# Moving a quantized activation's transposition from DMA transposes to VectorE block transposes, with three norm buffers instead of two

## The diff under test

- The DMA transposes are gone. Each normed block of 128 tokens is transposed on VectorE in squares of 32 by 32, and 16 plain DMA transfers a superblock put the squares where `raw` has them. The tokens of a superblock thereby stand in another order on the free axis; `x1l` and the output are read and written in that order, by four transfers of 32 partitions each instead of one.
- For the first superblock this is done in tiles 2 and 3 of stage 1 (`round_block`: clamp, shift, transpose on VectorE, then 32 small transfers into DRAM, and one load of `raw` later). For the others, `xqs` is loaded as it stands at the superblock's second group, VectorE clamps eight pieces, ScalarE subtracts the offset from each, and VectorE transposes it, one piece in each group (for superblock 1, two transposes and two subtractions a group); the 16 transfers go out in groups 12 and 13 (for superblock 1 all in group 13). The differences `tt` are formed two a group in the last two groups of the superblock before (for superblock 1 in group 15 and in its own first one) instead of one a group.
- `x1st` and `t16` have three buffers each instead of two, up to the last two tiles of stage 1.
- The squares run between the gates instead of ahead of them; the weight's activation stands one gate later.
- The reload of `w1w` is in another order, and its last six transfers wait for groups of stage 2.

```diff
+def ring(b):
+    return (b % 3, b // 3) if b < B3 else (b % 2, (B3 + 2 - b % 2) // 3 + (b - B3) // 2)
...
-    x1st = [sb(f"x1st{i}", [128, D], BF16, ACT0 + 86016 + i * 2048) for i in range(2)]
-    t16 = [sb(f"t16_{i}", [128, D], F16, ACT0 + 90112 + i * 2048) for i in range(2)]
+    x1st = [sb(f"x1st{i}", [128, D], BF16, (ACT0 + 86016, ACT0 + 88064, SL + 30720)[i]) for i in range(3)]
+    t16 = [sb(f"t16_{i}", [128, D], F16, (ACT0 + 90112, ACT0 + 92160, SL + 32768)[i]) for i in range(3)]
...
+            def round_block(b):
+
+                tb = t16[ring(b)[0]]
+                E.wait_ge(sem["t16v"], b + 1)
+                E.tensor_scalar(out=tb[:], in0=tb[:], scalar1=FOFF - 128.0, scalar2=FOFF + 127.0,
+                                op0=ALU.max, op1=ALU.min).then_inc(sem["rk0"], 1)
+                E.wait_ge(sem["rk0"], b + 1)
+                E.tensor_scalar(out=tb[:], in0=tb[:], scalar1=FOFF, scalar2=None,
+                                op0=ALU.subtract, op1=ALU.bypass).then_inc(sem["rq0"], 1)
+                E.wait_ge(sem["rq0"], b + 1)
+                E.transpose(ht[b // 4][:, :, b % 4, :], tb.rearrange("p (f j) -> p f j", f=32)
+                            ).then_inc(sem["tp0"], 1)
...
+                for i in range(8):
+
+                    if n < NB and s + 1 < NS and g == (9 + i // 2 if s == 0 else 4 + i):
...
+                        E.wait_ge(sem["rs"], 8 * s + i + 1)
+                        E.transpose(ttg[(s + 1) % 2][:, :, i, :],
+                                    rawg[(s + 1) % 2][:, i, :].rearrange("p (f j) -> p f j", f=32)
+                                    ).then_inc(sem["tp"], 1)
+                for i in range(8):
+                    if n < NB and s + 1 < NS and g == (4 if s == 0 else 3) + i:
...
+                        E.tensor_scalar(out=rawg[(s + 1) % 2][:, i, :], in0=rawg[(s + 1) % 2][:, i, :],
+                                        scalar1=FOFF - 128.0, scalar2=FOFF + 127.0,
+                                        op0=ALU.max, op1=ALU.min).then_inc(sem["rk"], 1)
...
+                    s1 = 1 if n in (NG - 1, NG) else s + 1
+                    if n < NB and s1 < NS and n == (NG - 1 + i // 2 if s1 == 1 else NG * s1 - 2 + i // 2):
+                        rw, tw = raw[s1 % 2], tt[s1 % 2]
+                        E.wait_ge(sem[f"d_rg{s1 % 2}"], regrouped(s1))
...
+                    if 0 <= t - 1 < NT - 1 and e < 4:
+
+                        b = 4 * (t - 1) + e
+                        E.wait_ge(sem["r1v"], 2 * b + 2)
+                        if b >= 1:
+                            E.wait_ge(sem["sqv"], b)
+                        E.activation(out=sq[:], in_=r1[b % 4][:], func=AF.Square,
+                                     accum_out=ssq[:, (t - 1) % 2, e:e + 1]).then_inc(sem["sqv"], 1)
...
+                for c in range(8):
+
+                    if n < NB and s + 1 < NS and g == (8 + c // 2 if s == 0 else 3 + c):
+                        E.wait_ge(sem["rk"], 8 * s + c + 1)
+                        E.activation(out=rawg[(s + 1) % 2][:, c, :], in_=rawg[(s + 1) % 2][:, c, :],
+                                     func=AF.Identity, bias=c_sub[:]).then_inc(sem["rs"], 1)
...
-                E.dma_start(out=out_g[n], in_=r2[n % 3][:]).then_inc(sem[f"d_out{n % 3}"], 16)
+                for q in range(4):
+                    E.dma_start(out=out_g[n // 4, n % 4, q], in_=r2[n % 3][q * 32:(q + 1) * 32]
+                                ).then_inc(sem[f"d_out{n % 3}"], 16)
...
-                    for i in range(2):
-                        E.wait_ge(sem[f"d_xqs{i}"], 16 * 4)
-                    for hf in range(2):
-                        E.dma_start_transpose(out=raw[0][:, hf], in_=xqs[hf * 512:(hf + 1) * 512, :]
-                                              ).then_inc(sem["d_raw0"], 16)
+                    E.wait_ge(sem["d_xq00"], 256)
+                    E.wait_ge(sem["d_xq01"], 256)
+                    E.dma_start(out=raw[0][:], in_=xq0[:]).then_inc(sem["d_raw0"], 16)
...
-                    for hf in range(2):
-                        r0 = (s + 1) * 1024 + hf * 512
-                        E.dma_start_transpose(out=raw[(s + 1) % 2][:, hf], in_=xqs[r0:r0 + 512, :]
-                                              ).then_inc(sem[f"d_raw{(s + 1) % 2}"], 16)
...
+                    E.dma_start(out=rawg[(s + 1) % 2], in_=xqs[(s + 1) * 1024:(s + 2) * 1024, :]
+                                .rearrange("(g p) e -> p g e", p=128)).then_inc(sem[f"d_raw{(s + 1) % 2}"], 16)
+                if s + 1 < NS and g in ((13,) if s == 0 else (12, 13)):
+
+                    E.wait_ge(sem["tp"], 8 * (s + 1))
+                    for tb in (range(4) if s == 0 else (0, 1) if g == 12 else (2, 3)):
+                        for q in range(4):
+                            c0 = (tb % 2) * 256
+                            E.dma_start(out=raw[(s + 1) % 2][q * 32:(q + 1) * 32, tb // 2, :, c0:c0 + 256],
+                                        in_=ttg[(s + 1) % 2][tb * 32:(tb + 1) * 32].rearrange(
+                                            "p (k q) g j -> p q k (g j)", q=4)[:, q]
+                                        ).then_inc(sem[f"d_rg{(s + 1) % 2}"], 16)
```

More of the change, by code:

```diff
@@ L32, with stored, storedq, prior @@
 SLOT = 7168
+B3 = 4 * (NT - 2)
+def ring(b):
+    return (b % 3, b // 3) if b < B3 else (b % 2, (B3 + 2 - b % 2) // 3 + (b - B3) // 2)
+def stored(n, i):
+    return 16 * sum(1 for b in range(n) if ring(b)[0] == i)
+def storedq(n, i):
+    return 16 * sum(1 for b in range(8, n) if ring(b)[0] == i)
+def prior(b):
+    return max([c for c in range(b) if ring(c)[0] == ring(b)[0]], default=-1)
+def regrouped(s):
+    return 256 * ((s + 1) // 2)
 A11, A12, A22, S1, S2, S3, S4 = range(7)
@@ L61, in build_nc @@
     CONST = 16512
-    W = CONST + 1280
+    W = CONST + 1312
     ACT0 = W + NG * SLOT
@@ L82, in build_nc @@
     c_off = sb("c_off", [128, 1], F32, CONST + 544)
+    c_sub = sb("c_sub", [128, 1], F32, CONST + 1280)
     qc16 = sb("qc16", [128, 32], F16, CONST + 576)
@@ L105, in build_nc @@
     wg = sb("wg", [128, DC, D], BF16, ACT0 + 16384)
-    r1 = [sb(f"r1_{i}", [128, D], F32, ACT0 + 32768 + i * 4096) for i in range(4)]
-    xt = [sb(f"xt{i}", [128, D], F32, ACT0 + 49152 + i * 4096) for i in range(3)]
-    zt = [sb(f"zt{i}", [128, TA], F32, ACT0 + 61440 + i * 2048) for i in range(2)]
+    r1 = [sb(f"r1_{i}", [128, D], F32, ACT0 + 49152 + i * 4096) for i in range(4)]
+    xt = [sb(f"xt{i}", [128, D], F32, ACT0 + 32768 + i * 4096) for i in range(3)]
+    zt = [sb(f"zt{i}", [128, TA], F32, ACT0 + 45056 + i * 2048) for i in range(2)]
     w1f = sb("w1f", [128, 4, 512], F32, ACT0 + 65536)
@@ L130, in build_nc @@
     assert W + 2 * SLOT + 16384 + 4096 <= SL
+    ht = [sb(f"ht{i}", [128, 32, 4, 32], F16, W + 26624 + i * 8192) for i in range(2)]
     raw = [sb(f"raw{i}", [128, 2, DC, TA], F16, ACT0 + i * 32768) for i in range(2)]
@@ L147, in build_nc @@
     b2r = sb("b2r", [128, D], BF16, ACT0 + 94208)
-    x1s_g = x1s.rearrange("(n b p) e -> n p b e", p=128, b=2)
-    out_g = out_d.rearrange("(n b p) e -> n p b e", p=128, b=2)
+    x1s_g = x1s.rearrange("(s b g t j) e -> s t g j b e", b=2, g=4, t=4, j=32)
+    out_g = out_d.rearrange("(s b g t j) e -> s t g j b e", b=2, g=4, t=4, j=32)
+    rawg = [r.rearrange("p a k c -> p (a k c)").rearrange("p (g e) -> p g e", g=8) for r in raw]
+    ttg = [r.rearrange("p a k c -> p (a k c)").rearrange("p (f g j) -> p f g j", f=32, g=8) for r in tt]
     def halves(bank):
@@ L301, in _ @@
                     X, Y, Z = ps[n % 2], ps[6 + n % 2], ps[5 - n % 2]
-                    if g == 0:
-                        E.wait_ge(sem["rq"], 4 * s + 1)
+                    if n == 0:
+                        E.wait_ge(sem["d_raw0"], 16)
+                    elif g == 0:
+                        E.wait_ge(sem[f"d_rg{s % 2}"], regrouped(s))
                     if s == 0 and g >= RES:
@@ L434, in _ @@
             E.memset(c_eps[:], EPS)
+            E.memset(c_sub[:], -FOFF)
             E.memset(c_off[:], FOFF).then_inc(sem["const"], 1)
@@ L522, in _ @@
                                 E.wait_ge(sem["d_w1s"], 16 * (g - RES))
+                            if g == 3:
+                                E.wait_ge(sem["d_xq00"], 256)
+                            if g == 4:
+                                E.wait_ge(sem["d_xq00"], 256)
+                                E.wait_ge(sem["d_xq01"], 256)
                             E.tensor_scalar(out=wd[:, 0:3, :], in0=w1h[:, 0:3, :], scalar1=FOFF,
@@ L556, in _ @@
                                         op0=ALU.mult, op1=ALU.bypass).then_inc(sem["hbv"], 1)
[L557 to L570, removed]
+                    if v in (0, 1) and j in (3, 5, 7):
+                        round_block(4 * v + j // 2 - 1)
                     if t == NT and j == 4:
                         E.wait_ge(sem["g_mm"], 8 * NT)
-                        E.wait_ge(sem["rq"], 4)
+                        E.wait_ge(sem["d_raw0"], 16)
```

(105 more changed lines are left out.)

15 lines of the change are left out of this document (8 added, 7 removed).

## What the kernel has to compute

```python
# stage 1
ug = jnp.einsum('bld,ed->ble', x, W_in)
u, gate = jnp.split(ug, 2, axis=-1)
...
_, hs = jax.lax.scan(step, h0, xs)
y = jnp.einsum('bln,dn->bld', hs, W_C)
z = y * jax.nn.silu(gate) + x * D
x1 = _layernorm(x + jnp.einsum('bld,ed->ble', z, W_out))
# stage 2
xq = clip(round(x1 * 16), -128, 127) / 16
h = relu(fixed_quant(jnp.einsum('bsi,oi->bso', xq, wq) + bq))
# stage 3
out = _layernorm(x1 + jnp.einsum('bsi,oi->bso', hq, w2q) + b2q)
```

## Baseline

| what | value |
|---|---|
| three runs | 2251.44, 2256.23 and 2329.19 us, median 2256.23 us |
| profiled execution, its own time | 2241.62 us |
| profiled execution, span of its slowest core (core 4) | 2240.1 us |
| span of the 8 cores | 2221.8 to 2240.1 us |
| TensorE matmul busy | 2115.9 us, 94% of the span |
| VectorE busy | 1413.0 us, 63% |
| ScalarE busy | 877.0 us, 39% |
| stages on the slowest core | stage 1 to about 645 us, stage 2 to about 1455 us, then stage 3 |

### One profiled run, no edit

How to read it: one execution, slowest core, us unless ns; L and a number is a source line. 1 busy time by engine, 2 the same in 40 slices (tenths; PEclk the granted TensorE clock), 3 DMA queues, 4 the chain that set the end, 5 groups by cost and what they waited for, 6 DMA issues and landing times.

```text
span 2240.1 us, 31053 instructions; the slowest of 8 cores (2221.8 to 2240.1 us)
## 1 busy us (share of the span) xinstructions
PE 2115.9 (94%) x9664; PEld 947.1 (42%) x9664; DVE 1413.0 (63%) x2357; ACT 877.0 (39%) x1157; POOL 235.2 (10%) x164
## 2 busy tenths in 40 slices
PE   4998999999889899999999999999999999999998
PEld 2443434444334344444444444444444444444443
DVE  0565656666665777768677775566666665666664
ACT  1466666777655455545455444401001001001101
POOL 1000000000000010000000000022212212211210
PEclk9999999999999999999999999999999999999999
DMA  9656576676675465564646457744344334334332
GB/s 148 158 145 193 141 214 170 219 214 193 194 291 155 140 175 159 158 172 141 172 142 188 137 142 225 238 168 162 138 150 165 147 144 166 151 136 174 151 132 104
DMA packets 205824, 375.87 MB, mean 168 GB/s; under 512 B 75488, under 2 KB 143072, under 8 KB 197216
## 3 DMA queue, kind: packets, MB, share of 16 engines
q1 hardware_dynamic: 183376, 275.84, 37.7%
q0 software_dynamic: 13568, 64.49, 12.5%
q10 hardware_dynamic: 8720, 33.56, 3.8%
HBM read 222.86 MB, written 158.07 MB: 170 GB/s over the span
## 4 chain that ended last, share of the span: by engine, by line
PE 73%; DMA 11%; ACT 4%; DVE 4%; issue 4%; SPq 3%; DVEq 0%; ACTq 0%; POOL 0%; POOLq 0%
PE ps L278 9%; DMA xqs<-t 6%; PE ps L413 5%; PE ps L386 5%; PE ps L426 5%; PE ps L421 5%; PE ps L407 5%; PE ps L377 5%; PE ps L391 5%; PE ps L344 4%; PE ps L338 4%; PE ps L360 4%; PE ps L330 4%; PE ps L353 4%; PE ps L311 4%
## 5 line engine op out<-in xcount | busy, mean ns | idle before, releaser
L266 PE MATMUL ps<-wo,z 128*128 128x512 bf16 x960 | 218.8, 387 | 35.4 <-DVE r L493 27.6
L1078 POOL TENSOR_TENSOR r<-x1l,b2r 128x1024 f32<-128x1024 bf16 x64 | 166.8, 2627 | 717.5 <-DMA x1l<-x1s 579.7
L993 ACT ACTIVATE rsd<-mv,c_eps 128x2 f32<-128x2 f32 x31 | 9.2, 295 | 589.6 <-DVE mv L769 589.6
L278 PE MATMUL ps<-xb,wg 128*128 128x512 bf16 x960 | 227.5, 383 | 7.0 <-ACT sg L908 7.0
L987 ACT ACTIVATE snc<-ps,b1o 128x512 f32<-128x512 f32 x128 | 88.0, 687 | 209.1 <-PE ps L360 209.1
L266 PEld LDWEIGHTS ps<-wo,z 128*128 128x128 bf16 x960 | 93.1, 99 | 159.5 <-issue 56.1
L493 DVE SCALAR_TENSOR_TENSOR r<-ps,xt 128x512 f32<-128x512 f32 x128 | 87.9, 688 | 111.8 <-ACT t L890 97.0
L709 DVE TENSOR_TENSOR hqt<-ps,snb 128x512 f16<-128x512 f32 x128 | 88.2, 689 | 96.1 <-PE ps L344 96.1
L278 PEld LDWEIGHTS ps<-xb,wg 128*128 128x128 bf16 x960 | 94.5, 99 | 126.3 <-issue 18.2
L593 DVE TENSOR_TENSOR zt<-ps,sg 128x512 f32<-128x512 f32 x120 | 83.0, 692 | 102.7 <-PE ps L291 100.9
L344 PE MATMUL ps<-raw,w1w 128*128 128x512 f16 x512 | 132.7, 382 | 14.1 <-DVE hqt L721 14.0
(11 more groups left out here) (181 smaller groups left out, 3309.4 us busy)
## 6 DMA issues: line engine op xcount, KB each, us to landing
hqs<-hqt SPq DMA_DIRECT2D x128, 512.0 KB, 3.5
hr<-hqs SPq DMA_DIRECT2D x32, 2048.0 KB, 8.2
xt<-xtm SPq DMA_DIRECT2D x64, 512.0 KB, 5.4
out_d<-r ACTq DMA_DIRECT2D x31, 1024.0 KB, 4.7
xb<-xfm POOLq DMA_DIRECT2D x16, 1024.0 KB, 10.0
w1f<-w_d SPq DMA_DIRECT2D x16, 1024.0 KB, 6.8
x1s<-x1st SPq DMA_DIRECT2D x64, 256.0 KB, 5.4
xqs<-t SPq DMA_DIRECT2D x64, 256.0 KB, 5.1
```

What stands on the lines that cost most here:

```text
L266: mm = E.matmul(ps[2 + (16 * u + 8 + j) % 3][:, :], zz[:, k, (j // 2) * 128:(j // 2 + 1) * 128], wo[:, k, (j % 2) * 512:(j % 2 + 1) * 512] ...
L278: mm = E.matmul(ps[5 + i % 3][:, :], wg[:, k, e * 128:(e + 1) * 128], x[:, k, :], start=(k == 0), stop=(k == DC - 1))
L1078: E.tensor_tensor(out=r2[n % 3][:, blk, :], in0=x1l[:, blk, :], in1=b2r[:], op=ALU.add).then_inc(sem["xi"], 1)
```

## Timing with the edit

The edit cost 9.1% of the run time.

The changed kernel takes 2462.42 us (median; the kernel before in the same comparison 2258.35 us): 1.091 times the time before, 95% interval 1.088 to 1.095. The profiled execution took 2462.79 us, with spans of 2439.8 to 2461.2 us; its slowest core is core 2.

What follows compares the result with a forecast made beforehand. TensorE was taken to bound the kernel, so only its idle time could be won: 20 + 15 + 7 - 10 = 32 us, with the clock about 36 us less, giving 2220 us, between 2188 and 2262 us.

Steps and rivals of the forecast that it cites:

- off TensorE's path since VectorE has room: Stage 2: new VectorE clamps (about half of 0.69 us) and transposed pieces (one to one and a half us) cost TensorE nothing.
- the regrouping transfers: Seven superblock boundaries: the 16 transfers come shortly before `tt` waits for them; 1 us lost at each boundary allowed.
- strongest way to the other side: Seven boundaries: late transfers hold VectorE and TensorE some 10 us each; 2287 us; slower by over 2% had chance 0.12.
- the clock was expected to give back a few us: Whole kernel: beyond the 32 us sum, a few more us from the clock, making about 36 us less.
- stage 1 and the passage: Stage 1: about 20 of 38 us idle back; passage to stage 2: 15 of 21 us back without DMA transposes.
- the 7 us forecast: Behind the first later DMA transpose: 7 of 9 us idle back, as 7.1 are one wait for `hqt`.

## Looking back

### Why the prediction was wrong

Forecast were 2220 us, 36 us less than before; measured were 2462 us, 204 us more. Stage 2, where the time was lost, runs 8 superblocks of 16 groups, each group seven products on TensorE.

- **Main cause, in one sentence:** in stage 2 ScalarE, whose operations run in program order, stands in eight of the 16 groups of six superblocks on a clamp that VectorE does in the same group, behind a 1.24 us transpose or, in the first of the eight, behind the wait for a load, so its psum evacuations (the copies of finished products out of psum) and with them TensorE's seventh product of the group come late; with the subtraction and the transpose moved one group later, and no work taken away, the kernel took 2310.2 instead of 2462.4 us, and TensorE's wait for that evacuation fell from 136.4 to 6.8 us.
- **The step that failed:** the new clamps and transposes were put "off TensorE's path since VectorE has room", so at no cost. The size of the new VectorE work was judged rightly: a clamp of 128x1024 takes 0.385 us and a transposed piece 1.24 us, about as estimated, and VectorE is busy for 61% of the span. What was missing is the order: a third engine, ScalarE, was put between two VectorE operations, its 1.15 us subtraction was not priced at all, and it was not asked whether what it waits for is ready when it gets there. Room on an engine says nothing about when, within a group of 6 us, the result comes. Superblock 0 of the changed kernel itself points the same way: there, but for the last one, the subtractions stand one to four groups behind their clamps, and although two of them and two transposes fall into one group, the groups that start at 666.57 and 672.67 us have no wait of TensorE that the profile lists. The next group, from 678.77 us, in which the last clamp and its subtraction fall together, has waits of 3.38 and 2.06 us.
- **The second term that was mis-sized:** the regrouping transfers, put at 1 us for each of seven boundaries between superblocks. VectorE waited 73.0 us for them in seven waits, 10.4 us each, and TensorE behind it about 61 us for VectorE's sums of products (`hqt`): issuing them alone takes 14 us for a superblock, and VectorE reaches the first operation that reads the transferred data before the last has landed. With the first cause already removed and the load put earlier, leaving out 12 of the 16 transfers took the kernel from 2301.9 to 2235.2 us. The prediction had this as its strongest way to the other side, with "some 10 us at each of seven boundaries", which is what came; it was priced as a tail instead of being worked out from the two groups that the transfers have. Even that way led only to 2287 us: it did not have the handover of the main cause.
- **A cost that was counted as a gain:** the clock was expected to give back a few us. After the long stalls, and after some of the short ones of 2.2 to 2.5 us, TensorE ran for a while at the lower of its two levels (1.2 GHz, up to 634 instead of 379 ns for a matmul). From superblock 1 to the end of stage 2 about the same number of recorded matmuls kept TensorE busy for 746.6 us in the changed kernel and 681.1 us in the one with both causes reduced (the handover one group later, the load earlier, 4 of the 16 transfers). So of the 237 us between these two stretches 65 are clock, beside (939 - 746.6) - (702 - 681.1) = 171 us more of idle time. With VectorE's and ScalarE's work unchanged the granted clock went from 0.90 to 0.95 when only the order was mended, and to 0.99 with fewer transfers as well: the lower clock came and went with the stalls.
- **What was right:** stage 1 and the passage. About 35 us were expected (20 in stage 1, 15 at the passage to stage 2). On the slowest cores stage 2 began 51.8 us earlier: from 60 us to that point TensorE's idle time fell from 55.1 to 20.3 us, which is the 35 us, and the rest is busy time, at a granted clock of 0.97 before and 0.99 after. ScalarE's wait for a norm buffer fell from 71.9 to 21.2 us, and the output product's wait for the residual sums from 27.6 to 1.6 us. Which of the third buffers, the moved squares and the missing DMA transposes did how much of it was not separated.
- **What did not come:** the 7 us forecast from the end of the wait for `hqt` behind the first later DMA transpose. That wait has gone, but superblock 0 and the boundary behind it have new ones: 8.9 us for a copy out of psum (`sna`), behind a store of `hqt` on which VectorE stood 13.88 us, and 6.5 us for the first regrouped block. From its first product to that of superblock 1, superblock 0 took 133.2 us instead of 114.4 us: 19 us lost that no experiment here takes up.

With both causes reduced 2235.2 us are left, 1% below the kernel before, but with 4 of 16 transfers this kernel leaves out work; what all of the transfers would cost if they had more time was not tried.

### What to carry to other kernels

When an operation is moved to an engine that evacuates psum, ask of each such operation what it waits for and where, in the producer's program, that stands: a handover within the same group put the producer's queue in front of the evacuation here, and one group of distance won 152 us. A busy share (here 61% for VectorE and 37% for ScalarE) can't show this; the line that a wait names can. For many small transfers count the issue time on the queue (here 0.7 us each) and the place of the first reader in program order before calling them hidden.

### What the runs showed of the hardware

In some executions two neighbouring cores ran a stretch at an average granted clock of 0.81 while TensorE was busy with hardly a gap. Core 1 in the run with the subtraction one group later, in windows of 20 us (stretch, us, busy us with the recorded matmuls, granted clock, DMA share, GB/s):

```profile
120.00:140.00 20.00, 20.00 (x78) 0.81 0.59 158
140.00:160.00 20.00, 20.00 (x78) 0.81 0.34 106
160.00:180.00 20.00, 20.00 (x78) 0.81 0.67 176
...
220.00:240.00 20.00, 20.00 (x95) 1.00 0.81 224
```

Core 2 of the same die records 89 or 90 matmuls in each of the first three windows, at 1.00. Cores 0 and 1 began stage 2 at 614.0 and 612.0 us, the other six between 590.7 and 596.1 us, so this cost some 20 us; no wait of TensorE in these windows explains it. Core 1 is the slowest of that run: the gain of 152 us from the later subtraction is, if anything, too small by this. The Trainium skill, "TensorE: Matmul & The Clock Gate", section "Seeing it yourself", tells of a peak-current limiter that holds a whole die at 13/16 of 2.4 GHz under dense matmuls. The trace agrees with the level (13/16 is 0.8125), but in this execution it is two cores of the die and not the whole of it; no run here shows what sets it off.

Issuing a regrouping transfer of 128 KB took SyncE's queue 0.71 us as a median (0.59 to 1.83), about twice the 0.36 us of a 2 MB load of `xqs` into `raw` from the same queue. The Trainium skill, "DMA: Bandwidth & Descriptors", section "Issuing engines are not separate DMA queues", calls the time to initiate a DMA usually small relative to the DMA itself; for one of these transfers, 0.71 us stand against a median of 4.1 us from issue to landing. But one queue issues all 16 in turn, and their 14 us are more than three times those 4.1 us.
